# A selective scan whose input term comes from DMA-laid diagonals of B, four outputs per block weighed by ScalarE

### What is the reference?

```python
x_dbl = jnp.einsum('bkdl,kcd->bkcl', xs, x_proj_weight)
dts, Bs, Cs = jnp.split(x_dbl, [R, R + N], axis=2)          # R = 12, N = 16
delta = jax.nn.softplus(jnp.einsum('bkrl,kdr->bkdl', dts, dt_projs_weight) + dt_projs_bias[...])
def step(h, inp):
    u_l, d_l, B_l, C_l = inp
    dA = jnp.exp(d_l[..., None] * A)
    h = dA * h + d_l[..., None] * B_l[:, :, None, :] * u_l[..., None]
    return h, jnp.sum(h * C_l[:, :, None, :], axis=-1)
```

### What does the change do?

- **Input term.** The columns of B and C of a block are copied to SBUF as pairs of states (`take_cols`). Four DMAs for each block, issued by ScalarE (`keep_diagonal`), write the B values on the diagonals of zeroed matrices in DRAM, 8 bytes (two states) at a time; four DMAs of 1 MB each, issued by SyncE (`load_diagonal`), bring them to SBUF. TensorE uses them for all 16 states.
- **Output.** Of the 16 states, 12 are multiplied by C on GpSimd. The other 4 (`ACT_C`) are turned by TensorE (`lay_aside`), weighed by a column of C on ScalarE while leaving PSUM (`weigh`), and turned back and summed by TensorE with an ordinary matmul against the identity (`add_weighed`).
- `scale`, `diagonal`, the bfloat16 parts (`high`, `middle`, `subtract`, `low_row`), `spread_c` and VectorE's `times_c` are gone. The softplus steps, and the orders of all engines, are laid anew.

```diff
 # constants: zeros written to `spread` in DRAM once, at the start
+                    sp.dma_start(spread[i, g], zeros).then_inc(cleared, 16)
-POOL_C = (0, 1, 2, 4, 5, 6, 8, 9, 10, 12, 13, 14)
-DVE_C = tuple(n for n in range(NS) if n not in POOL_C)
-DIAGONAL = (2, 6, 10, 14)
+ACT_C = (4, 7, 11, 14)
+POOL_C = tuple(n for n in range(NS) if n not in ACT_C)
-RC = 4
+RC = 5
+PARTS4 = 4
+GROUPS = NS // PARTS4
 # VectorE
-            def times_c(b, n):
...
-                nc.vector.tensor_tensor(out, out, each, ALU.mult).then_inc(at["hc_ready"], 1)
 # TensorE, turn_back
-                if n in DIAGONAL:
...
-                        ins = nc.tensor.matmul(bank(b, n, t)[:, j * 128:(j + 1) * 128], turned[b % 2][:, j, t * 128:(t + 1) * 128],
-                                               diagonals[no % 2][:, j, :], start=True, stop=True)
...
+                group = GROUPS * b + n // PARTS4
+                if n % PARTS4 == 0 and t == 0:
+                    pe.wait_ge(at[D_IN[group % 2]], 16 * (group // 2 + 1))
                 for j in range(N4):
-                    ins = nc.tensor.transpose(bank(b, n, t)[:, j * 128:(j + 1) * 128],
-                                              scaled[nth(b, n, SCALED) % 2][:, j, t * 128:(t + 1) * 128], m.ident[:, :])
+                    ins = nc.tensor.matmul(bank(t)[:, j * 128:(j + 1) * 128], turned[b % 2][:, j, t * 128:(t + 1) * 128],
+                                           diagonals[group % 2][:, n % PARTS4 // 2, j, :, n % 2], start=True, stop=True)
 # TensorE, new: lay_aside and add_weighed, each for 4 states x 4 pieces x 3 tiles
+                for t in range(N2):
+                    ins = nc.tensor.transpose(aside(b, f"states{n}.{j}")[:, t * 128:(t + 1) * 128],
+                                              states(b, n, t)[:, j * 128:(j + 1) * 128], m.ident[:, :])
...
+                for t in range(N2):
+                    ins = nc.tensor.matmul(m.ps[:, t, j * 128:(j + 1) * 128], m.ident[:, :], weighed[:, h % HR, t * 128:(t + 1) * 128],
+                                           start=False, stop=(last_in_bank(n, t) and j == N4 - 1))
 # ScalarE, new: keep_diagonal (the small writes) and weigh
+                act.dma_start(diagonal_rows(b, g), rows_cols[:, b % 2, PARTS4 // 2 * g:PARTS4 // 2 * (g + 1), :, :].rearrange("p q j n -> p (q j) n")).then_inc(at[D_KEPT[GROUPS * (b % 2) + g]], 16)
...
+                nc.scalar.activation(weighed[:, h % HR, :], aside(b, f"states{n}.{j}")[:, 0:D2], ACT.Copy,
+                                     scale=rows_cols[:, b % 2, (NS + n) // 2, j, n % 2:n % 2 + 1]).then_inc(at["aside_out"], 1)
 # ScalarE, gone: scale (29 pieces a block) and diagonal (16 a block); GpSimd, gone: scale (19 a block)
 # SyncE, new
+                sp.dma_start(diagonals[group % 2], spread[b % 2, g].rearrange("p (q j c n) -> p q j c n", q=PARTS4 // 2, j=N4, n=2)
+                             ).then_inc(at[D_IN[group % 2]], 16)
```

More of the change, by code:

```diff
@@ L125, in take, with constants, _ @@
         return a
-def constants(m):
+def constants(m, spread):
     nc = m.nc
-    with Stage(nc, "filled", "cut", "grouped") as (filled, cut, grouped), nc.Block() as block:
+    m.start(0)
+    zeros = m.take(spread.shape[3])
+    with Stage(nc, "filled", "cleared", "grouped") as (filled, cleared, grouped), nc.Block() as block:
+        @block.sync
+        def _(sp):
+            sp.wait_ge(filled, 2)
+            for i in range(2):
+                for g in range(spread.shape[1]):
+                    sp.dma_start(spread[i, g], zeros).then_inc(cleared, 16)
+            sp.wait_ge(cleared, 32 * spread.shape[1])
         @block.gpsimd
@@ L1347, in scan_weights, with numbers, selective_scan @@
     return (xpw, dtw, aneg, dtb, dsk), loads
-def selective_scan(m, xc, y, weights, rows, a):
+def numbers(order, per_block):
+    no, count = {}, 0
+    for b in range(-2, BLOCKS + 3):
+        for what, ahead in order:
+            if 0 <= b + ahead < BLOCKS:
+                no[b + ahead, what] = count
+                count += 1
+    assert count == per_block * BLOCKS
+    return no
+def selective_scan(m, xc, y, weights, rows, spread, a):
     nc = m.nc
@@ L1357, in selective_scan @@
     m.start(0)
-    m.take(2 * N2, P + DTR)
+    m.take(2 * N2, ROWS44)
     cbc = [m.take(T) for _ in range(RC - 1)] + [m.spare]
+    y_turned = [m.take(T) for _ in range(2)]
     delta = m.take(2, N2, T)
-    du = m.take(2, N2, T)
+    du = m.take(N2, T)
     hs = m.take(HS, N2 * T)
     turned = [m.take(N4, D2) for _ in range(2)]
-    scaled = (m.scaled, m.take(N4, D2))
-    y_turned = m.take(T)
-    diagonals = [m.take(N4, 128) for _ in range(2)]
+    diagonals = [m.take(PARTS4 // 2 * N4, 256).rearrange("p (q j) (c n) -> p q j c n", j=N4, n=2) for _ in range(2)]
     assert m.top <= 6 * SLOT, m.top
+    weighed = m.scaled
     xd, sp_e = m.xd, m.sp_e
[L1369 to L1373, removed]
+    rows_cols = m.cols
     skip = y[:, :, L - 128:]
-    IN, CB, AH = 3, 6, 7
+    IN, ASIDE = 3, 6
     def block_of(b, v, t):
@@ L1408, in nth, with last_in_bank @@
         return len(which) * b + which.index(n)
[L1410 to L1420, removed]
     def summed(b, n, t):
-        return NS * b + SUMS[t].index(n) + 1
+        return len(POOL_C) * b + SUMS[t].index(n) + 1
+    def last_in_bank(n, t):
+        return BANK_ENDS[t] == n
     def exists(b):
@@ L1482, in _ @@
                 past, ahead = b - 1, b + 1
-                times_c(past, 15)
+                scan(past, 14, 0)
+                scan(past, 14, 1)
+                scan(past, 14, 2)
+                scan(past, 15, 0)
+                scan(past, 15, 1)
+                scan(past, 15, 2)
+                scan(b, 0, 0)
+                scan(b, 0, 1)
+                scan(b, 0, 2)
                 scan(b, 1, 0)
@@ L1505, in _ @@
                 scan(b, 7, 1)
+                scan(b, 7, 2)
                 correct(ahead, 1)
-                scan(b, 7, 2)
                 scan(b, 8, 0)
@@ L1527, in _, with free_aside, rows_of, turn_rows @@
                 scan(b, 13, 2)
[L1528 to L1537, removed]
         @block.tensor
         def _(pe):
-            def rows_of(b, t):
+            def free_aside(b, what):
+                no = aside_no[b, what]
+                if no >= 2:
+                    pe.wait_ge(at["aside_out"], no - 1)
+            def rows_of(b):
                 if not exists(b):
                     return
[L1544 to L1553, removed]
+                free_aside(b, "rows")
+                if b >= 2 * NT:
+                    pe.wait_ge(at["xpw_in"], 32 * (b // NT - 1))
+                for t in range(N2):
+                    ins = nc.tensor.matmul(shaped(b, aside(b, "rows")[0:ROWS44, :]), xpw[:, b // NT % 2, t, :], block_of(b, xc, t),
+                                           start=(t == 0), stop=(t == N2 - 1))
+                ins.then_inc(at["aside_mm"], 1)
+            def turn_rows(b):
+                if not exists(b):
+                    return
+                free_aside(b, "cols")
+                pe.wait_ge(at["aside_out"], taken(b, "rows"))
+                for c in range(N4):
+                    ins = nc.tensor.transpose(aside(b, "cols")[:, c * 2 * NS:(c + 1) * 2 * NS], xd[0:2 * NS, c * 128:(c + 1) * 128],
+                                              m.ident[0:2 * NS, 0:2 * NS])
+                ins.then_inc(at["aside_mm"], 1)
+            def delta_of(b, t):
                 if not exists(b):
@@ L1618, in turn_back, with lay_aside @@
                 ins.then_inc(at["back_mm"], 1)
-            def spread_c(b, n):
+            def lay_aside(b, n, j):
                 if not exists(b):
                     return
-                pe.wait_ge(at["parts_out"], b + 1)
-                if nth(b, n, DVE_C):
-                    pe.wait_ge(at["hc_ready"], nth(b, n, DVE_C))
-                nc.tensor.matmul(m.ps[:, CB, :], m.sel[:, NS + n:NS + n + 1].broadcast_to([P, 128]),
-                                 parts[0:P, b % 2, :], start=True, stop=True).then_inc(at["c_mm"], 1)
+                free_aside(b, f"states{n}.{j}")
+                pe.wait_ge(at["scanned"], N2 * (NS * b + n + 1))
+                for t in range(N2):
+                    ins = nc.tensor.transpose(aside(b, f"states{n}.{j}")[:, t * 128:(t + 1) * 128],
+                                              states(b, n, t)[:, j * 128:(j + 1) * 128], m.ident[:, :])
+                ins.then_inc(at["aside_mm"], 1)
@@ new lines, in add_weighed @@
+            def add_weighed(b, n, j):
+                if not exists(b):
+                    return
+                h = N4 * nth(b, n, ACT_C) + j
+                pe.wait_ge(at["aside_out"], taken(b, f"states{n}.{j}"))
+                for t in range(N2):
+                    ins = nc.tensor.matmul(m.ps[:, t, j * 128:(j + 1) * 128], m.ident[:, :], weighed[:, h % HR, t * 128:(t + 1) * 128],
+                                           start=False, stop=(last_in_bank(n, t) and j == N4 - 1))
```

(255 more changed lines are left out.)

572 lines of the change are left out of this document (198 added, 374 removed), and 4 rows, old and new, of the table ASIDE_USES.

### Where does the old version spend its time?

The page is one execution under the profiler, slowest core; times in us unless marked ns, Lnnn a source line. Parts: engine busy times, 40 slices in busy tenths (PEclk is TensorE's granted clock), DMA queues, the critical chain, the costliest instruction groups (busy, mean ns, idle before and its releaser), DMA issues. The chain is left out here.

```text
span 26328.3 us, 441002 instructions
## 1 busy us (share of the span) xinstructions
PE 24250.9 (92%) x150944; PEld 17914.1 (68%) x150944; DVE 22430.6 (85%) x22384; ACT 21136.1 (80%) x41992; POOL 20375.4 (77%) x13385
## 2 busy tenths in 40 slices
PE   8999989998899988999889998899988999889998
PEld 4688646886468864688646886468864688646886
DVE  6799867998679986799867998679986799867998
ACT  5799757997579975799757997579975799757997
POOL 3699846998369984699836998369983699836998
PEclk9999999999999999999999999999999999999999
DMA  0111101111011110111101111011110111101111
GB/s 9 35 51 50 44 6 36 51 51 44 6 36 51 51 44 6 36 51 51 44 6 36 50 51 44 5 36 51 51 44 5 36 51 51 44 5 36 51 51 44
DMA packets 650166, 986.83 MB, mean 37 GB/s; under 512 B 204448, under 2 KB 221728, under 8 KB 644640
## 3 DMA queue, kind: packets, MB, share of 16 engines
q1 hardware_dynamic: 647904, 957.96, 12.7%
HBM read 890.60 MB, written 67.11 MB: 36 GB/s over the span
## 5 line engine op out<-in xcount | busy, mean ns | idle before, releaser
L1453 DVE TENSOR_TENSOR_SCAN arena<-arena,ps 128x512 f32<-128x512 f32 x12288 | 14606.2, 1258 | 161.7 <-PE ps L1616 123.8
L1853 ACT ACTIVATE arena<-arena 128x512 f32<-128x512 f32 x12288 | 8415.9, 720 | 80.7 <-PE ps L1655 80.5
L2070 POOL TENSOR_TENSOR arena<-arena 128x1536 f32<-128x1536 f32 x2304 | 7985.0, 3478 | 9.0 <-ACT arena L1885 8.6
L1655 PE MATMUL ps<-ident,arena 128*128 128x128 f32 x49152 | 6598.3, 274 | 24.5 <-POOL arena L2070 10.1
L1655 PEld LDWEIGHTS ps<-ident,arena 128*128 128x128 f32 x49152 | 5589.1, 141 | 556.9 <-issue 447.7
L1608 PE MATMUL ps<-arena 128*128 128x128 f32 x24576 | 3187.2, 279 | 362.4 <-DVE arena L1453 362.0
L1608 PEld LDWEIGHTS ps<-arena 128*128 128x128 f32 x24576 | 2926.8, 192 | 668.2 <-DVE arena L1453 470.3
L1616 PE MATMUL ps<-ident,arena 128*128 128x128 f32 x18432 | 2657.8, 275 | 161.4 <-DVE arena L1453 156.1
L1616 PE MATMUL ps<-ident,scaled 128*128 128x128 f32 x18432 | 2620.3, 274 | 78.8 <-DVE arena L1453 77.5
L2070 POOL TENSOR_TENSOR arena<-arena,spare 128x1536 f32<-128x1536 f32 x768 | 2666.0, 3471 | 27.1 <-ACT arena L1885 11.0
L1616 PEld LDWEIGHTS ps<-ident,arena 128*128 128x128 f32 x18432 | 2093.6, 141 | 595.0 <-DVE arena L1453 405.9
(11 more groups left out here) (203 smaller groups left out, 37364.6 us busy)
## 6 DMA issues: line engine op xcount, KB each, us to landing
arena<-rows SPq DMA_DIRECT2D x2304, 256.0 KB, 3.1
spare<-rows SPq DMA_DIRECT2D x768, 256.0 KB, 3.1
arena<-x SPq DMA_DIRECT2D x18, 1536.0 KB, 13.0
x<-arena SPq DMA_DIRECT2D x16, 1536.0 KB, 10.7
arena<-x SPq DMA_DIRECT2D x64, 384.0 KB, 8.4
out<-arena SPq DMA_DIRECT2D x64, 384.0 KB, 3.0
rows<-xd SPq DMA_DIRECT2D x256, 64.0 KB, 1.6
arena<-L_conv_fc_w SPq DMA_DIRECT2D x16, 576.0 KB, 5.3
```

The costliest lines, as they stand in the source:

```text
L1453: nc.vector.tensor_tensor_scan(flip(states(b, n, t)), flip(states(b, n, t)), flip(bank(b, n, t)), carry[:, k, N2 * n + t:N2 * n + t + 1], ...
L1655: ins = nc.tensor.matmul(m.ps[:, t, j * 128:(j + 1) * 128], states(b, n, t)[:, j * 128:(j + 1) * 128], m.ident[:, :], start=(n == SUMS[t][ ...
L1853: nc.scalar.activation(states(b, n, t), delta[:, b % 2, t, :], ACT.Exp, scale=aneg[:, b // NT, t, n:n + 1]).then_inc(at["da_ready"], 1)
L2070: nc.gpsimd.tensor_tensor(out, out, each, ALU.mult).then_inc(at["hp_ready"], 1)
```

### What were the times without the change?

| what | value |
|---|---|
| time, median of 3 runs (lowest to highest) | 26323.75 us (26310.17 to 26324.59) |
| span of the profiled execution | 26328.3 us |
| TensorE busy | 24250.9 us, 92% |
| VectorE busy | 22430.6 us, 85% |
| ScalarE busy | 21136.1 us, 80% |
| GpSimd busy | 20375.4 us, 77% |
| `scan` (L1453), VectorE, 12288 instructions | 14606.2 us, 1258 ns each |
| `times_c` on GpSimd (L2070), 2304 + 768 instructions | 7985.0 + 2666.0 us |
| DMA moved | 986.83 MB, 37 GB/s |

### What was predicted before the run?

TensorE alone was taken as the limit: 62.5 us a block plus 24.9 makes 87.4, with 1 us of waits 88.4, which is 23.7 more than before; times 256 is 6070 us, giving 32,400 us, range 31,300 to 34,000.

### Faster or slower?

New time over old: 1.2158, so slower.

| | before | after |
|---|---|---|
| time, median | 26324.17 us (4 runs, 26310.17 to 26326.45) | 32005.52 us (4 runs, 31983.24 to 32017.36) |
| TensorE instructions | 150944 | 210432 |
| TensorE busy | 24250.9 us, 92% | 30567.9 us, 96% |
| VectorE, ScalarE, GpSimd busy | 85%, 80%, 77% | 68%, 58%, 55% |
| DMA moved | 986.83 MB | 2072.24 MB |

The ratio is 1.2158 (95% interval 1.2141 to 1.2175): the change costs 5681 us, which is 22.2 us for each of the 256 blocks. The predicted range of 31,300 to 34,000 us holds the time; its middle, 32,400, is 395 us too high.

The account below looks back on a forecast made before the run.

Parts of the forecast that it names:

- relieving VectorE, ScalarE and GpSimd: In a scan stage: VectorE loses 6.9 us a block, ScalarE and GpSimd their scalings, but TensorE alone becomes the limit.
- The price of a product: On TensorE: a diagonal product is two passes 0.112 us apart, a transpose one instruction, 0.11 us apart.
- the 144 added passes: In `turn_back`: each block's 144 transposes become products, 144 more passes, +16.3 us.
- TensorE's work before: TensorE in a scan stage: busy 193.27 of 200 us, taken as 62.5 us a block.
- the 24.9 us of passes: TensorE's net added work a block, +24.9 us, bringing its need to 87.4 us.
- The 1 us a block added for waits in the fixed order: TensorE's fixed order: 1 us of waits added, making 88.4 us a block.
- the steps that went: On TensorE: `spread_c`, the subtraction and the bfloat16 turning of B are gone, about 2.2 us by their widths.
- slow small writes: Diagonals' DMA: if the 4096 writes of 8 bytes are slow, C and diagonals load late, time above 32,400 us.
- The other side: Product passes overlap so well that VectorE sets a block of 57.8 us, giving 24,600 us; faster had chance 0.04.

### Why was the prediction right, and what was off in its sum?

The main cause of the slowdown is TensorE's work. The input term of all 16 states is now formed by ordinary float32 products with diagonals of B, two passes each, where 12 states used transposes of one pass; and four states are summed by products with the identity. With transposes in place of only the first of these, for all 16 states (the multiplication by B left out, all DMAs kept), the changed kernel took 26,248 us in place of 32,006; with transposes for both, 25,403 us, against 26,324 before.

**What bounds the block.** The prediction said that relieving VectorE, ScalarE and GpSimd, all full before, would gain nothing, because TensorE had some 2 us a block to spare and would get 25 us more. After the change TensorE is busy 200.00 of 200 us in a scan stage and VectorE 142.75. Right.

**The price of a product.** It was read as two passes 0.112 us apart, against one of 0.11 for a transpose, from four states of the kernel before that already used diagonals. The prediction gave the 144 added passes 16.3 us a block. Making that many products in the kernel before, with the identity in place of diagonals, and changing nothing else, took 29,701 us against 26,317, or 13.2 us a block, after TensorE's idle time was used up. The Trainium skill, page "Perfetto Trace Analysis", section "Transposes", says to make a logical transpose with the transpose mode and not with an ordinary matmul; that run agrees, with 0.22 us for a product and 0.11 us for a transpose of a 128x128 float32 tile. The products of the changed kernel are no such transposes: one kind multiplies by B as well, the other adds the weighed values unturned. Making the latter transposes all the same, with the wrong result, returned 5.5 us a block, where 96 x 0.111 - 48 x 0.109 makes 5.4.

**The sum came out 395 us (1.2%) too high.** It put a block at 88.4 us, 23.7 more than before; measured were 22.2 more. Three terms account for it:

- TensorE's work before was mis-sized. The prediction took its busy time, 62.5 us a block. Reading adjacent values, with the step of the third point away, the changed kernel was 21.3 us a block slower than before (31,781 us); from 64.7 + 21.3 = 86.0 us, less the 24.9 us of passes that the prediction added, the work before was 61.1 us. This is what is left over when the other terms are taken as they stand, but two other ways come close to it. The kernel before with products in place of its transposes gives 64.7 + 13.2 - 16.3 = 61.6 us, less 0.6 of idle time that it still has, 61.0. The distances from start to start in the trace of the kernel before, added up for a block, give an estimate of 60.7 us: 360 transposes at 0.1095 make 39.4, 96 passes of products at 0.112 make 10.8, and 29 other matmuls 10.5. Busy time counts each matmul to its end in the pipeline, 0.27 us where the next one starts after 0.11, so it counts part of every gap as work: 1.4 us too much. The Trainium skill, the same page, section "Identifying the Most-Contended Engine", warns that matmul busy time is no good measure of how close TensorE is to roofline; the trace agrees in so far as the busy time was off by that 1.4 us, here upwards.
- The 1 us a block added for waits in the fixed order did not come: TensorE had no gap.
- The moving operand's step of 8 bytes was not in the sum. Taking adjacent values instead brought 32,006 down to 31,781 us, 0.9 us a block.

88.4 - 1.4 - 1.0 + 0.9 is 86.9 us, and 64.7 + 22.2 the same. Since the first of the three is a remainder, the exact agreement is by construction; the checks on it leave some 0.4 us open. Of that, 0.3 lies in the added passes: the steps that went (the spreading of C, the subtraction and the bfloat16 turning of B) were put at 2.2 us and take 2.3 from start to start in the trace of before, and the new turning of the rows of B and C, 0.4 us, was not in the sum.

**The DMA.** The prediction named slow small writes as what could push the time up. They do not: with nearly all diagonal writes and loads left out, and TensorE's passes kept, the time was 31,988 us against 32,006, the same within the interval. The writes are issued a block ahead and the loads go into two buffers, so both stay off the path; the same DMAs also kept up with a block of 61 us, at 119 GB/s.

**The other side.** Had products overlapped for nothing, VectorE would have set 57.8 us a block and 24,600 us. With both products made transposes VectorE did become the limit, but at 61.1 us a block and 25,403 us. Part of the gap to 57.8 is shown: VectorE's three corrections of the softplus took 1428 ns each there instead of the 662 ns of the kernel before, 2.3 us a block. VectorE was idle for 0.8 us a block, and its scans took 1259 ns each where they took 1257.

### What carries over to other kernels?

Count passes before moving work onto TensorE: an ordinary float32 product of a 128x128 tile is two, a transpose one, and folding a multiplication into a product that replaces a transpose doubles its price. When three engines are full and the fourth is at 97%, relief of the three is worth only what the fourth has left; take its rate from start to start of dense runs, since its busy time also holds the ends of pipelined matmuls. The relief of the three is real but out of reach: without the extra passes, and without the scaling by B and the correct sum that they give, the changed kernel ran 3.5% faster than the kernel before.

### What did the runs show of the hardware?

**A step of 8 bytes in a float32 moving operand costs 2%.** Passes start 0.1144 us apart with it and 0.1119 without. The Trainium skill, page "SBUF — State Buffer", section "Door 1: The DMA port swizzle (why `[64,N]` ≈ `[32,N]`)", has lines of 16 bytes, with full bandwidth for two accesses to a line; by that a step of two float32 would be free, and these runs have it slightly dearer, 224 us in the launch. The measurement decides.

**A VectorE instruction with two SBUF inputs waited for GpSimd.** The correction of the softplus reads `sp_e` from SBUF where it read PSUM before. Its durations before, after, and with `turn_back` as transposes (min/median/max in ns; 1300 to 1900 us, for the full change the whole span), each in a fence of its own:

```profile
L1474 DVE SCALAR_TENSOR_TENSOR sp_e<-arena,ps x29: 653/660/673, 1301.8 to 1896.0; 128x512 f32<-128x512 f32 x29
```

```profile
L1473 DVE SCALAR_TENSOR_TENSOR sp_e<-arena,sp_e x768: 665/668/1791, 945.3 to 31605.0; 128x512 f32<-128x512 f32 x192
```

```profile
L1473 DVE SCALAR_TENSOR_TENSOR sp_e<-arena,sp_e x28: 664/1728/2067, 1309.9 to 1893.4; 128x512 f32<-128x512 f32 x28
```

The shortest is the same in all three, but with an SBUF input and GpSimd at 82% busy the median is 1728 ns. The timeline of that kernel shows one long and one short case, and what GpSimd did (start, length):

```profile
1324.22 3.46 POOL L2045 TENSOR_TENSOR arena<-arena 128x1536 f32<-128x1536 f32 x1
1326.17 2.07 DVE L1473 SCALAR_TENSOR_TENSOR sp_e<-arena,sp_e 128x512 f32<-128x512 f32 x1
...
1343.64 0.67 DVE L1473 SCALAR_TENSOR_TENSOR sp_e<-arena,sp_e 128x512 f32<-128x512 f32 x1
1344.39 1.28 POOL L2053 TENSOR_TENSOR arena<-arena,sp_e 128x512 f32<-128x512 f32 x1 [2.00 <-DVE sp_e L1473]
```

Of its 28 corrections from 1300 to 1900 us, 19 started while GpSimd was in a multiplication by C (L2045); each of them ended 0.54 to 0.56 us after that one did. The other 9 ran while GpSimd was idle and took 0.66 or 0.67 us. In the kernel before, all 29 ran beside a GpSimd instruction and took 0.65 to 0.67 us, with one input in PSUM. The Trainium skill's account ("SBUF — State Buffer", section "Who interferes with whom") is that the second pair of VectorE's ports is GpSimd's; the trace agrees, with those times. In the full change the long cases cost nothing that shows, as TensorE was the limit and VectorE was idle for 28% of a scan stage.
